# Where the weight sum S3 of the next gate/up group stands in VectorE's program

**Profile.** How to read it: one execution, slowest core, us unless ns; L and a number is a source line. 1 busy time by engine, 2 the same in 40 slices (tenths; PEclk the granted TensorE clock), 3 DMA queues, 4 the chain that set the end, 5 groups by cost and what they waited for, 6 DMA issues and landing times.

```text
span 3752.3 us, 52875 instructions; the slowest of 8 cores (3594.8 to 3752.3 us)
## 1 busy us (share of the span) xinstructions
PE 3494.7 (93%) x20056; PEld 1980.4 (53%) x20056; DVE 2155.2 (57%) x2464; ACT 292.5 (8%) x358; POOL 301.9 (8%) x491
## 2 busy tenths in 40 slices
PE   5988889889888889999999999999999999999999
PEld 3455555555555555555566666666544444444444
DVE  5655555555555655666667667777533343336555
ACT  4100000000000000000000000000000000001111
POOL 1011011011101101111000000000000001100000
PEclk8999999999999999999999999999999999999999
DMA  8687887787788778888755555555777768898997
GB/s 233 115 127 122 129 129 126 127 132 121 128 127 131 124 123 141 144 143 144 133 110 122 107 115 107 120 120 117 201 164 153 170 139 156 157 206 214 237 232 203
DMA packets 130390, 548.63 MB, mean 146 GB/s; under 512 B 14048, under 2 KB 41568, under 8 KB 100064
## 3 DMA queue, kind: packets, MB, share of 16 engines
q0 software_dynamic: 65088, 383.81, 62.8%
q1 hardware_dynamic: 62896, 133.26, 10.3%
q10 hardware_dynamic: 2160, 28.18, 2.1%
HBM read 766.52 MB, written 149.88 MB: 244 GB/s over the span
## 4 chain that ended last, share of the span: by engine, by line
PE 75%; DMA 16%; DVE 4%; issue 4%; ACT 1%; DVEq 0%; SPq 0%; POOL 0%; POOLq 0%; ACTq 0%
PE pr L560 45%; PE prc L592 22%; DMA wh<-wgu 13%; PE prc L560 8%; DMA xs<-x 1%; DVE u L1164 1%; DMA hop<-hT 1%; DMA wh<-wd 1%; DMA srb<-sT 1%; DMA xrb<-xc 0%; DVE wb L1088 0%; DVE u L1050 0%; DVE bns L879 0%; ACT xn L748 0%; PE prc L554 0%
## 5 line engine op out<-in xcount | busy, mean ns | idle before, releaser
L560 PE MATMUL pr<-xop,wh 128*128 128x512 f16 x5536 | 1241.4, 380 | 1.6 <-ACT xop L758 1.4
L560 PEld LDWEIGHTS pr<-xop,wh 128*128 128x128 f16 x5536 | 543.1, 98 | 607.3 <-issue 11.2
L560 PE MATMUL pr<-hop,wh 128*128 128x512 bf16 x3440 | 757.1, 381 | 15.0 <-DVE wh L934 6.7
L934 DVE TENSOR_TENSOR wh<-wh,wh 128x4096 f16<-128x4096 f16 (+2 forms) x264 | 582.2, 2206 | 314.3 <-DMA wh<-wgu 248.0
L560 PEld LDWEIGHTS pr<-hop,wh 128*128 128x128 f16 x3440 | 337.6, 98 | 425.9 <-issue 27.0
L592 PE MATMUL prc<-xop,wh 128*128 128x256 f16 x2952 | 372.4, 277 | 3.0 <-DVE u L1055 3.0
L592 PEld LDWEIGHTS prc<-xop,wh 128*128 128x128 f16 x2952 | 291.4, 100 | 74.0 <-issue 5.1
L592 PE MATMUL prc<-tqT,qbh 128*128 128x256 f16 x984 | 147.9, 301 | 177.2 <-DVE u L1050 177.2
L560 PE MATMUL prc<-hop,wh 128*128 128x512 bf16 x1376 | 306.2, 380 | 0.0
L442 POOL DMA_DIRECT2D wh<-wgu x172 | 94.0, 547 | 1956.0 <-PE prc L592 1057.8
L560 PE MATMUL pr<-xop,wb 128*128 128x512 f16 x1024 | 228.8, 379 | 0.0
(11 more groups left out here) (120 smaller groups left out, 2507.5 us busy)
## 6 DMA issues: line engine op xcount, KB each, us to landing
wh<-wgu POOLq DMA_DIRECT2D x172, 1024.0 KB, 11.7
ma<-mask POOLq DMA_DIRECT2D x128, 512.0 KB, 16.7
wh<-wd POOLq DMA_DIRECT2D x64, 896.0 KB, 10.0
wb<-wm POOLq DMA_DIRECT2D x32, 1024.0 KB, 8.8
wh<-wd POOLq DMA_DIRECT2D x32, 960.0 KB, 12.7
hop<-hT ACTq DMA_DIRECT2D x10, 1792.0 KB, 14.7
hT<-hx SPq DMA_DIRECT2D x43, 384.0 KB, 2.8
xs<-x SPq DMA_DIRECT2D x16, 1024.0 KB, 29.4
```

Source lines behind the costliest of these rows:

```text
L560: ins = te.matmul(ps[:, m * 512:(m + 1) * 512], w[:, (m * kt + k) * 128:(m * kt + k + 1) * 128], x[:, k * 512:(k + 1) * 512], start=(first ...
L934: ve.tensor_tensor(dst[:, 0:kt * 256], a[:, 0:kt * 256], b[:, 0:kt * 256], op).then_inc(s, 1)
```

**Timings so far.**

| | before |
|---|---|
| time, median of 2 runs | 3807.04 us (3804.85 to 3809.23) |
| the profiled execution's own time | 3753.84 us |
| its span on the slowest core (core 1) | 3752.3 us |
| spans of the eight cores | 3594.8 (core 5) to 3752.3 us |
| TensorE busy (matmul) | 3494.7 us, 93% |
| VectorE busy | 2155.2 us, 57% |
| 300 to 1860 us, core 1: TensorE busy, granted clock, DMA busy | 1398.0 of 1560 us, 0.95, 81% |
| 300 to 1860 us, core 5: the same | 1498.2 of 1560 us, 0.99, 81% |
| TensorE's wait for e1 (line 1050), 300 to 1860 us: core 1, core 0, core 5 | 159.7, 150.1, 53.2 us |
| the same on core 1, 1860 to 2330 us | 1.4 us |
| load of a weight block, issue to landing, median | 11.7 us (14.9 from 1190 to 1262 us) |

**Computes.**

```
xn  = layernorm(x)                                        # x: (8192 tokens, 4096)
s   = xn @ (weight * (blocks of mask, summed, > 0)).T     # weight (4096, 4096), blocks of 32 x 32
g   = silu(xn @ w_gate.T * s_gate) * (xn @ w_up.T * s_up) # int32 weights (11008, 4096)
ffn = g @ w_down.T * s_down                               # (4096, 11008)
out = x + s * silu(ffn)
```

**Modification.** The call that makes S3 of the next gate/up group moves from its place between S1 and C12 to the end of the loop's body for a group, behind the product of up with silu(gate) (h_b). It does so for the groups 2 to 41, whose next group is gate/up. No instruction is added or taken away.

```diff
@@ -1352,8 +1352,6 @@
                         s1(n + 1)
                         if n in TURNS:
                             tx(n, "T2")
-                        if kind(n + 1) == "gu":
-                            s3(n + 1)
                         mask_reds(n, 6)
                         c12(n)
                         e1(n, P4, u3)
@@ -1365,6 +1363,8 @@
                         q4(n, P4)
                         if kd == "gu":
                             h_b(n, 1)
+                        if kind(n + 1) == "gu":
+                            s3(n + 1)
                         continue
```

**Forecast.** While the mask is summed, TensorE was taken as bound by one wait per group. About 5 us saved, times 29, gave 145 us, less 13 us for tighter transfers: 3807 - 132 = 3675 us, range 3622 to 3745.

**Effect.** The kernel now needs 4.0% less time.

| | before | changed |
|---|---|---|
| ratio of the times | 1 | 0.9604 (95% interval 0.9582 to 0.9627) |
| times side by side | 3735.8, 3745.1, 3754.5 us | 3598.9 to 3604.8 us |
| the profiled execution's own time | 3753.84 us | 3599.11 us |
| its span on the slowest core | 3752.3 us (core 1) | 3597.6 us (core 7) |
| spans of the eight cores | 3594.8 to 3752.3 us | 3554.4 to 3597.6 us |

By the ratio the 3807 us of before become 3656 us: 4.0% faster. (Beside the changed kernel the kernel before took 3735.8 to 3754.5 us, and the ratio rests on that comparison.) The times compared are those of runs in which no half of the chip was granted a clearly lower clock than the other; in other runs both kernels took up to about 4200 us. On core 1 the stretch with the mask sum is 186.6 us shorter (1635.8 to 1449.2 us), nearly all of that core's 197.9 us.

The account below looks back on a forecast made before the run.

Parts of the forecast that it names:

- Main cause: End of each mask-sum group: VectorE's S3 waits for A11 ahead of C12 and e1, stopping TensorE 29 times, 159.7 us in all.
- e1: VectorE addition, not a run: TensorE waits for it in P4, 5.5 us each time; the next, in P6, gains a 1.3 us wait.
- e4: VectorE addition out of PSUM, not a run: forecast to come about 2.0 us later behind the moved S3.
- e2: VectorE addition out of PSUM, not a run: the next one P4 needs after e1; the forecast gives it no size.
- What is gained in one group: From P4 to the next P1: next group starts at about 1218.1 in place of 1226.1, 8.0 us saved, 6.5 net.
- What is given back: Start of the next group: S3 delays e3, e4 and S2 by about 2.0 us; new waits of 1.3 and 0.2 us.
- e3: VectorE addition out of PSUM, not a run: beside P1, forecast to come about 2.0 us later behind the moved S3.
- groups without the mask: Groups outside the mask sum: nothing waits there, and S3 at the end costs at most tenths.
- The average over the groups: Over the mask-sum groups: the average wait is shorter, so about 5 us net, times 29, gives 145 us.
- The 13 us taken off for tighter transfers: Weight loads: closer groups make the DMA engines, 82% busy, tighter, so loads land a little later; 13 us off the gain.
- The rival: Slowest core limited by transfers: the wait moves to P1, a new wait eats the rest, 3815 us; no separate chance given.

**Why the prediction was right, and which of its terms were off.**

The forecast was 3675 us (3622 to 3745), faster by over 2%. The measured ratio of 0.9604 makes 3656 us of the 3807.

**Main cause: right.** The forecast said that VectorE, which works in order, stood before S3 (a sum of weights for the next group) until the next group's block A11 had landed, and so held back C12 and e1, two additions of the running group (e1 to e4 are those by which VectorE takes TensorE's partial results out of PSUM). TensorE waits for e1 in P4, the last of a group's seven products. That is the cause. In the trace of the kernel before, core 1's VectorE idles 9.04 us until the load lands, then makes S3 (2.29 us), C12 (1.22 us) and e1, and TensorE stops for 7.10 us. From 300 to 1860 us, while the mask is summed, the wait for e1 fell from 159.7 us, all in P4, to 20.4 us, none in P4, on core 1 with the change. With nothing but the wait for the load put back at the old place, the kernel took 0.970 of before (0.9593 to 0.9808); with nothing but 2.3 us of work put back there, in the same comparison, it took 0.951 (0.949 to 0.9527). With S3 at its old place and A11 made to land earlier (two pieces of the mask sum, loads added into DRAM on the same queue, issued behind it in place of ahead), the times were 3594.8 and 3603.2 us against 3803.5 at best for the kernel before, with 3.2 us of waits for e1 left on core 1. With S3 moved only behind e1 the wait went to e2, the next addition that P4 needs (92.4 us on core 1), and one run took 3704.4 us.

**Work or wait: the wait, and the work only behind it.** The forecast took the load's landing and S3's work off the way together. Work without the wait cost next to nothing: 4.4 us at the old place, twice that of S3, cost 0.2% over the changed kernel (3633.3 against 3626.8 us at best). VectorE was idle ahead of C12 for 2.5 to 3.0 us a group on core 1, and much of the rest stood in place of a wait for A11 at P1, the first product of the next group (on the slowest cores the waits for e1, e2 and e4 rose by 41.4 us and the wait at P1 fell by 33.5). The wait without the work brought back only part of the loss: 0.970 of before where the work alone took 0.951, and 80.8 us of waits for e1 in P4 where the kernel before had 159.7. The difference, 2.7 us for each of its 29 waits, is about S3's 2.29 us: once VectorE has stood until the load lands, its idle time is used up and S3 counts in full. What the change takes away is thus the wait and S3 behind it together, and the wait is what makes both cost.

**What is gained in one group: undersized.** The forecast had the group go from 55 us to 48 or 49, P1 starting when A11 lands, 8.0 us sooner, less 1.5 us given back: 6.5 net. A group of the changed kernel takes 47.2 us on core 1 where the one shown of before took 54.75: 7.6 net. From the piece of P4 ahead of the stop to P1 it is 3.5 us in place of 12.3, thus 8.8 sooner, as P1 had not to wait for A11 there. A11 took 17.2 us from issue to landing in a group of the changed kernel against 19.7 us in one of before, and P1 of that core waited for it 5 times, 3.1 us in all (300 to 1860 us).

**What is given back: right in kind and nearly in size.** S3 now runs beside P1 (1171.49 us, P1 at 1171.36) and pushes e3 from 0.3 to 2.3 us behind the start of P1. TensorE waits 0.33 us for e4 and 0.54 us for the next e1. The piece that needs that e1 starts 11.6 us after P1 in place of 10.4: 1.2 us given back, where 1.5 us had been forecast (0.2 and 1.3). For groups without the mask "at most tenths" had been forecast. On core 1 TensorE waits 12.9 us for e1, e2, e4 and a load from 1645 to 2250 us, the stretch behind the mask sum; in the kernel before the same stretch (1835 to 2440 us) has 3.8 us. That is 9 us over some 9 groups, about 1 us each: small, but more than was forecast.

**The average over the groups: the term that was mis-sized.** The forecast scaled its 6.5 us down to about 5 us, as the average wait is shorter, and took that 29 times, 145 us. On core 1 the stretch from the first to the last piece of the mask sum shrank from 1635.8 to 1449.2 us, over 31 groups: 6.0 us a group, 187 us. Two things were missing. One is the 1.1 us by which the net gain of a group was too small. The other is that the window of 300 to 1860 us had left out three groups with a wait (32 waits and 177.2 us from 150 us on). What was not missing is the slower clock behind a stop, which is part of the forecast's 8.0 us. In the kernel before, on core 1, the windows of one group up to the stop, of the stop, and of the rest of P4 behind it read (us, busy times, granted clock, DMA share, GB/s):

```profile
1171.10:1214.80 43.70, 43.70 (x276) 26.68 (x274) 24.75 (x33) 1.01 (x1) 5.66 (x8) 1.00 0.77 123
1214.80:1222.00 7.20, 0.10 (x2) 0.06 (x2) 3.75 (x3) 0.41 (x1) 0.00 (x0) 0.74 0.99 137
1222.00:1226.20 4.20, 4.20 (x25) 3.11 (x26) 2.44 (x4) 2.05 (x4) 0.00 (x0) 0.63 0.95 182
```

The granted clock is 1.00 while TensorE is busy up to the stop, 0.63 in the 4.2 us behind it: part of that time at 1.2 and part at 2.4 GHz. The 24 matmuls there take 4.1 us where the changed kernel needs 2.6. That is 1.5 us on top of a stop of 7.1 us, and for the whole stretch the mean clock of core 1 goes from 0.95 to 1.00. The Trainium skill, "TensorE: Matmul & The Clock Gate", Part 1, tells of two states of this clock, 1.2 GHz after idleness and 2.4 GHz when busy; the trace agrees (1.87 us and 1.04 us for the same eight matmuls).

**The 13 us taken off for tighter transfers: right in kind, and different from core to core.** The loads of weight blocks landed later on some cores: the median from issue to landing, 300 to 1700 us, went from 12.1 to 15.1 us on core 7 and from 11.5 to 14.8 on core 4, but only from 14.2 to 14.3 on core 1. P1 waits 19.9 us for A11 on core 7, 3.1 us on core 1 (300 to 1860 us). Core 1, the slowest before, gained most (197.9 us), core 7 gained 98.3 and ended last, so that the spans of the slowest cores differ by 154.7 us. A sum made on the slowest core of before alone does not see this. The forecast of 132 us less lies near the measured 151 partly by luck: it was too small for core 1, and core 1 no longer decided.

**The rival: fell.** It said that the slowest core was limited by its transfers, so that the wait would only move to the start of P1 and the time would end at 3815 us. The wait did move there, but with 3.8 to 32.0 us on the eight cores, where core 1 had waited 177.2 us for e1 (150 to 1860 us), and the DMA engines had room: they went from 81% to 91% busy on core 1 (300 to 1860 us before, 300 to 1780 us after).

**What to carry to other kernels.**

An engine that works in order turns a wait for a load into a wait for everything behind it in its program. Where a trace says that TensorE waits for a short addition, look at what VectorE did just before: if it was idle for a load that the addition doesn't need, move the operation that needs the load behind the last result that the running stage wants, all the way, or make the load land earlier. Then size the gain by the wait plus the operation behind it. The same operation without the wait may fit into idle time and cost nothing: here 2.3 us of work alone took 0.951 of the time of before, the wait alone 0.970, both together 1. And check the sum on more than the slowest core, as another may end last.

**What the runs showed of the hardware.**

The order of issue on one queue was worth as much as the order of the arithmetic: 0.945 and 0.947 of before with S3 at its old place, 0.9604 in another comparison with S3 moved. With two pieces of the mask sum (512 KB each, added into DRAM) behind the load of A11 and not ahead, that load landed 13.1 us after its issue in place of 19.7 in a group of core 1, and the load of A12, now behind three pieces, took 19.7 in place of 14.3. The Trainium skill, "DMA: Bandwidth & Descriptors", section "Two DMAs through the same engine are not ordered", says that the descriptors of one queue of one engine start in order; the trace agrees as far as it goes, since what is issued ahead delays what is issued behind by several us.
